# Masking the last 401 columns of the attention weights on GpSimd instead of VectorE

**Profile.** One profiled execution on the slowest core, in us unless ns is written; L12 is line 12 of the kernel. 1 busy time (PEld: TensorE's weight loads), 2 busy tenths in 40 slices (PEclk: granted clock), 3 DMA queues, 4 the chain that ended last, 5 costly groups with the idle time before them and its releaser, 6 DMA issues.

```text
span 257.9 us, 5663 instructions
## 1 busy us (share of the span) xinstructions
PE 249.1 (97%) x1632; PEld 225.6 (87%) x1641; DVE 236.4 (92%) x1016; ACT 213.6 (83%) x322; POOL 148.3 (57%) x231
## 2 busy tenths in 40 slices
PE   8999999999999999999999999999999999899975
PEld 8899999999989988999988988998898879778854
DVE  3765899999999999999999989999999999989995
ACT  2579465864549999999999989999998899799691
POOL 3366272204679537868976799187355589342712
PEclk9999999999999999999999999999999999999999
DMA  6992102000200003040180205003003133033011
GB/s 207 327 330 83 64 3 61 5 0 22 62 8 15 1 3 61 22 85 20 20 146 0 71 14 104 22 3 81 4 12 72 41 84 43 3 94 85 7 41 62
DMA packets 25456, 15.40 MB, mean 60 GB/s; under 512 B 16272, under 2 KB 24464, under 8 KB 25424
## 3 DMA queue, kind: packets, MB, share of 16 engines
q1 hardware_dynamic: 24864, 14.24, 21.0%
q0 software_dynamic: 272, 0.79, 1.3%
q10 hardware_dynamic: 288, 0.00, 0.1%
HBM read 9.77 MB, written 2.10 MB: 46 GB/s over the span
## 4 chain that ended last, share of the span: by engine, by line
PE 57%; DVE 29%; issue 5%; DMA 4%; ACT 2%; SPq 1%; DVEq 1%; ACTq 0%
PE score L265 16%; DVE cand L1777 9%; PE bank L414 7%; PE bank L273 7%; PE bank L265 7%; DVE pT_low L1762 3%; PE bank L409 3%; PE bank L410 3%; PE bank L411 3%; DVE e_all L1810 3%; PE bank L469 3%; DMA wo_T<-in_L_xattn_Wo 3%; PE bank L445 2%; DVE g_max L1998 2%; DVE best L1787 2%
## 5 line engine op out<-in xcount | busy, mean ns | idle before, releaser
L1777 DVE MAX8 cand<-s_sb 128x8 f32<-128x50 f32 (+1 forms) x512 | 65.0, 201 | 5.0 <-ACT s_sb L1255 3.5
L265 PE MATMUL score<-k_high,q_low 128*128 128x400 f32 (+1 forms) x128 | 49.4, 386 | 0.0
L265 PE MATMUL score<-k_high,q_high 128*128 128x400 f32 (+1 forms) x128 | 44.1, 345 | 0.0
L265 PE MATMUL score<-k_low,q_high 128*128 128x400 f32 (+1 forms) x128 | 44.1, 345 | 0.0
L1255 ACT ACTIVATE s_sb<-score 128x400 f32<-128x400 f32 x64 | 31.5, 508 | 12.7 <-PE score L265 7.7
L414 PE MATMUL bank<-vo,pT 128*128 128x257 f32 (+1 forms) x160 | 38.9, 381 | 0.1
L409 PE MATMUL bank<-vo_high,pT_low 128*128 128x258 f32 x128 | 38.2, 298 | 0.0
L1032 POOL TENSOR_TENSOR g<-g,b_bc 128x512 f32<-128x512 f32 x24 | 30.7, 1295 | 11.6 <-ACT g L1336 11.6
L410 PE MATMUL bank<-vo_low,pT_high 128*128 128x258 f32 x128 | 36.2, 283 | 0.0
L411 PE MATMUL bank<-vo_high,pT_high 128*128 128x258 f32 x128 | 36.1, 282 | 0.0
L414 PEld LDWEIGHTS bank<-vo,pT 128*128 128x128 f32 (+1 forms) x160 | 28.6, 190 | 4.1 <-ACT pT L1311 0.8
(11 more groups left out here) (173 smaller groups left out, 627.5 us busy)
## 6 DMA issues: line engine op xcount, KB each, us to landing
x_in<-in_x SPq DMA_DIRECT2D x16, 128.0 KB, 2.5
w_sb<-in_L_ffn_w SPq DMA_DIRECT2D x2, 1024.0 KB, 10.5
x_res<-in_x SPq DMA_DIRECT2D x16, 128.0 KB, 2.3
out<-o_sb SPq DMA_DIRECT2D x16, 128.0 KB, 2.0
ctx_sb<-in_ctx SPq DMA_DIRECT2D x3, 400.0 KB, 7.0
b_bc<-in_L_ffn_b POOLq DMA_DIRECT2D x1, 512.0 KB, 3.8
ctx_sb<-in_ctx SPq DMA_DIRECT2D x1, 401.0 KB, 7.8
w_q<-in_L_xattn_Wq SPq DMA_DIRECT2D x1, 256.0 KB, 3.1
```

The source lines that it names most:

```text
L265: ins = pe.matmul(out, a, b, start=(i == 0), stop=(i == len(steps) - 1))
L1777: ins = dve.max(cand[:, t % 2, k:CAND:PIECES], s_sb[:, t % 2, k * PIECE:end])
```

**Starting point.**

| | before |
|---|---|
| median of 3 runs | 260.4 us |
| the profiled execution | 260.87 us |
| its span | 257.9 us |
| TensorE busy | 249.1 us (97%) |
| VectorE busy | 236.4 us (92%) |
| ScalarE busy | 213.6 us (83%) |
| GpSimd busy | 148.3 us (57%) |

**Computes.**

```python
q = query @ Wq.T + bq                      # query = layernorm(x), 2048 x 256
k = mem_state @ Wk.T + bk                  # mem_state = ctx_1024, 1601 x 256
v = mem_state @ Wv.T + bv
scores = jnp.einsum('btd,bsd->bts', q, k) * scale
vals, idx = jax.lax.top_k(scores, top_k)   # top_k = 32
scores = masked.at[b_ix, t_ix, idx].set(vals)   # all others -inf
attn = jax.nn.softmax(scores, axis=-1)
ctx = jnp.einsum('bts,bsd->btd', attn, v)
x = x + ctx @ Wo.T + bo
# then x + ffn(layernorm(x)):
#   bitlinear 256 -> 1024, gelu, bitlinear 1024 -> 256
#   bitlinear: rmsnorm, rows rounded to 8 bits, weights to -1, 0, 1
```

**Change tried.** VectorE's `weigh` covers columns 0 to 1199 of `e_all`. A new GpSimd function, `mask_rest`, covers columns 1200 to 1600 in two instructions: a compare of the scores with the tile's 32nd largest into `rest_kept` (one buffer of 401 columns), and a product of `e_all` with it. The third group of transposes, which holds column 1200, waits for it as well (the fourth stands behind it on TensorE); ScalarE's copy of the fourth chunk of scores two tiles on waits for it before it overwrites `s_sb`, and the last `best_8` two tiles on before it overwrites the threshold. `mask_rest(t)` is put into GpSimd's list, and the lists of all five engines' calls are in a new order; GpSimd's is shown at its beginning, the other lists are moved about in the same way, by one or several places.

```diff
@@ -41,6 +41,7 @@
 MAGIC = 12582912.0
 PIECE = 50
 PIECES = S // PIECE
+SHARE = 3 * WIDTH
 CAND = 8 * PIECES
 
...
+        rest_found, rest_masked = sem("rest_found"), sem("rest_masked")
...
             def turn_weights(t, q):
 
                 pe.wait_ge(p_ready, t + 1)
+                if q == 2:
+                    pe.wait_ge(rest_masked, t + 1)
                 lo, hi = QUADS[q]
                 turn_blocks(("p", t, q), TURN, [(e_all[:, t % 2, b * P:b * P + (P if b < SB - 1 else S_LAST)], (b - lo) * P)
                                                 for b in range(lo, hi)])
...
                     wait_drained(pool, ("out", t - 4))
                 pool.tensor_tensor(x2b[:, t % 4, :], x2[:, t % 4, :], b2_bc[:, :], ALU.add).then_inc(x2b_ready, 1)
 
+            def mask_rest(t):
+
+                u = t % 2
+                pool.wait_ge(topk_step[u], (t // 2 + 1) * TOPK_STEPS)
+                if t:
+                    pool.wait_ge(rest_masked, t)
+                pool.tensor_scalar(rest_kept[:, :], s_sb[:, u, SHARE:S], best[:, u, ROUNDS - 1, 7:8], None,
+                                   ALU.is_ge).then_inc(rest_found, 1)
+                pool.wait_ge(rest_found, t + 1)
+                pool.wait_ge(e_ready, t + 1)
+                pool.tensor_tensor(e_all[:, u, SHARE:S], e_all[:, u, SHARE:S], rest_kept[:, :],
+                                   ALU.mult).then_inc(rest_masked, 1)
+
             def root_1(t):
...
-            load_ffn_biases()
-            residual(0)
             normalise(1, 1)
             ternary(0)
+            split_queries(1)
+            mask_rest(0)
             normalise_scale(2)
             normalise(2, 0)
-            split_queries(1)
             normalise(2, 1)
+            residual(0)
+            residual(1)
+            mask_rest(1)
+            ternary(1)
+            split_queries(2)
+            mask_rest(2)
+            residual(2)
             normalise_scale(3)
-            residual(1)
-            split_queries(2)
-            residual(2)
-            normalise(3, 0)
...
                 act.wait_ge(s_ready, t * SC + c + 1)
                 if t >= 2:
                     act.wait_ge(p_ready, t - 1)
+                    if c == SC - 1:
+                        act.wait_ge(rest_masked, t - 1)
                 act.activation(s_sb[:, t % 2, at:at + n], score[c][:, 0:n], ACT.Copy).then_inc(s_copied, 1)
 
...
@@ -1784,6 +1820,8 @@
                     dve.wait_ge(cand_ready, (t + 1) * 2 * SC)
                 else:
                     dve.wait_ge(topk_step[u], base + 2 * k)
+                if k == ROUNDS - 1 and t >= 2:
+                    dve.wait_ge(rest_masked, t - 1)
                 dve.max(best[:, u, k, :], cand[:, u, 0:DEPTH[k] * PIECES]).then_inc(topk_step[u], 1)
 
             def negate_largest(t):
...
                 u = t % 2
                 dve.wait_ge(topk_step[u], (t // 2 + 1) * TOPK_STEPS)
                 dve.wait_ge(e_ready, t + 1)
-                dve.scalar_tensor_tensor(e_all[:, u, :], s_sb[:, u, :], least_kept(t), e_all[:, u, :],
+                dve.scalar_tensor_tensor(e_all[:, u, 0:SHARE], s_sb[:, u, 0:SHARE], least_kept(t), e_all[:, u, 0:SHARE],
                                          ALU.is_ge, ALU.mult).then_inc(masked, 1)
 
...
                         dve.match_replace(s_left[:, :], best_of_all[:, :], src, LOWEST).then_inc(general_step, 1)
                     dve.wait_ge(general_step, 2 * ROUNDS)
                     dve.wait_ge(masked, t + 1)
+                    dve.wait_ge(rest_masked, t + 1)
                     dve.scalar_tensor_tensor(e_all[:, u, :], s_left[:, :], LOWEST, e_all[:, u, :], ALU.is_equal,
                                              ALU.mult).then_inc(general_step, 1)
...
```

More of the change, by code:

```diff
@@ L842, in _ @@
             turn_y2(2)
+            load_x(6)
+            turn_y2(3)
+            load_residual(8)
+            turn_counts(8)
+            turn_counts(9)
+            turn_y2(4)
+            load_residual(9)
             store(0)
[L844 to L847, removed]
+            store(1)
+            store(2)
             load_x(7)
[L849 to L853, removed]
+            store(3)
             turn_y2(5)
             turn_counts(10)
-            store(2)
+            load_residual(10)
+            load_residual(11)
+            turn_counts(11)
             turn_y2(6)
-            store(3)
+            load_residual(12)
             store(4)
-            turn_counts(11)
             turn_counts(12)
-            load_residual(11)
             turn_y2(7)
-            load_residual(12)
+            load_residual(13)
             turn_counts(13)
-            load_residual(13)
+            turn_y2(8)
             store(5)
+            load_residual(14)
             store(6)
-            turn_y2(8)
-            load_residual(14)
             turn_counts(14)
+            load_residual(15)
             turn_y2(9)
+            store(7)
             turn_counts(15)
             turn_y2(10)
-            store(7)
-            load_residual(15)
             store(8)
             store(9)
+            store(10)
             turn_y2(11)
-            store(10)
             store(11)
@@ L1083, in _ @@
             quantise_1(0, 1)
+            normalise(3, 0)
+            residual(3)
+            normalise(3, 1)
             dequant_1(0)
+            mask_rest(3)
             add_bias(0, 0)
             add_bias(0, 1)
-            residual(3)
-            normalise_scale(4)
             add_bias(1, 0)
             add_bias(1, 1)
+            keep_residual(0, 0)
+            normalise_scale(4)
             split_queries(3)
@@ L1094, in _ @@
             scales_2(0)
-            keep_residual(0, 0)
+            normalise(4, 1)
+            mask_rest(4)
+            keep_residual(0, 1)
             scales_1(1)
@@ L1099, in _ @@
             dequant_1(1)
-            keep_residual(0, 1)
+            mask_rest(5)
+            dequant_2(0)
+            residual(5)
             add_bias(2, 0)
+            keep_residual(1, 0)
             add_bias(2, 1)
-            normalise(4, 1)
-            dequant_2(0)
+            normalise_scale(5)
+            keep_residual(1, 1)
             add_bias(3, 0)
+            split_queries(4)
             add_bias(3, 1)
-            split_queries(4)
-            normalise_scale(5)
-            residual(5)
+            mask_rest(6)
+            normalise(5, 0)
             scales_2(1)
-            dequant_2(1)
-            normalise(5, 0)
+            residual(6)
+            keep_residual(2, 0)
             scales_1(2)
+            dequant_1(2)
             quantise_1(2, 0)
             quantise_1(2, 1)
-            dequant_1(2)
-            residual(6)
-            keep_residual(1, 0)
-            keep_residual(1, 1)
+            mask_rest(7)
             normalise(5, 1)
+            residual(7)
+            dequant_2(1)
             add_bias(4, 0)
@@ L1137, in _ @@
             dequant_1(3)
-            keep_residual(2, 1)
+            normalise(6, 1)
+            mask_rest(9)
+            add_bias(6, 0)
+            add_bias(6, 1)
             keep_residual(3, 0)
-            add_bias(6, 0)
-            residual(9)
-            add_bias(6, 1)
-            residual(10)
             add_bias(7, 0)
             add_bias(7, 1)
+            residual(9)
+            keep_residual(3, 1)
+            scales_2(3)
             split_queries(6)
-            scales_2(3)
-            keep_residual(3, 1)
-            normalise_scale(7)
+            residual(10)
+            mask_rest(10)
             scales_1(4)
             quantise_1(4, 0)
-            normalise(7, 0)
             quantise_1(4, 1)
             dequant_1(4)
+            normalise_scale(7)
+            normalise(7, 0)
+            keep_residual(4, 0)
+            mask_rest(11)
+            add_bias(8, 0)
+            add_bias(8, 1)
             dequant_2(3)
             normalise(7, 1)
-            add_bias(8, 0)
-            add_bias(8, 1)
             add_bias(9, 0)
             add_bias(9, 1)
+            residual(11)
             split_queries(7)
+            residual(12)
             scales_2(4)
-            residual(11)
-            keep_residual(4, 0)
-            keep_residual(4, 1)
+            mask_rest(12)
+            residual(13)
+            dequant_2(4)
             scales_1(5)
             quantise_1(5, 0)
-            residual(12)
             quantise_1(5, 1)
             dequant_1(5)
+            keep_residual(4, 1)
+            mask_rest(13)
+            keep_residual(5, 0)
             add_bias(10, 0)
             add_bias(10, 1)
+            residual(14)
             add_bias(11, 0)
-            dequant_2(4)
             add_bias(11, 1)
-            keep_residual(5, 0)
-            residual(13)
-            residual(14)
+            mask_rest(14)
             scales_2(5)
@@ L1488, in _ @@
             exp_all(4)
-            squares(0)
-            lower_weights(1)
-            take_weights(4, 0)
-            take_weights(4, 1)
```

(263 more changed lines are left out.)

646 lines of the change are left out of this document (304 added, 342 removed).

**Outcome.** The kernel now needs 1.1% more time.

The changed kernel takes 263.89 us (median of 11 runs, 262.76 to 264.97) against 260.62 us for the kernel before in the same session (11 runs): a ratio of 1.0113, with a 95% interval of 1.0089 to 1.0137. It is slower by about 2.9 us by the ratio (the two medians lie 3.3 us apart).

A forecast was written before the change was run, and what follows sets the result against it. Neither engine alone was taken to set the pace: TensorE held 57% of the chain of waits, VectorE 29%. 260.4 - 2.8 (VectorE's saving) + 0.5 (late masks) gave 258.1 us, 8 times in 10 between 254.0 and 261.8.

The forecast's parts named there:

- The work fits in GpSimd's idle time: GpSimd's added compare and product, 32 us in all, run beside VectorE's masking and fit in GpSimd's idle time.
- Half a microsecond is given back by late masks: Masks finishing late on GpSimd add about 0.5 us to the kernel's time.
- The cost of the mask on GpSimd, 2 us a tile: On GpSimd, 401 columns: product about 1.0 us, compare hardly more; some 2 us a tile, 32 us in all.
- VectorE saves 0.47 us a tile, and only its share of the chain counts, 2.8 us: VectorE's masking shrinks from 1.88 to 1.41 us a tile; counted for about six tiles, it gains 2.8 us.
- The way to end slower that was named: GpSimd's in-order masks delay biases and queries, TensorE and ScalarE wait; 0.3 us a tile, ending 262.4 us; chance of slower 0.23.

**Why the prediction was wrong.**

The forecast was 258.1 us, faster; the kernel became slower, 263.89 us against 260.62.

The main cause is that the mask runs on GpSimd. A compare and a product of 401 columns, some 2.4 us a tile and 39 us in all, stand in GpSimd's list between the scales, normalised rows and biases that ScalarE and TensorE need, and GpSimd takes its list in order. Without the mask on GpSimd, all else as in the changed kernel, the time was 0.9928 of the kernel before; with it 1.0113: the mask costs 1.85%, 4.8 us. It is the running of the two instructions and not the waiting for their result: with the same two instructions working on a private tile that nobody waits for, the ratio stayed at 1.0109 (1.0041 to 1.0177); with every wait kept and only 8 columns masked it was 0.9858 (0.9802 to 0.9915).

Point by point:

- **The work fits in GpSimd's idle time.** This step failed. The idle time was real as an average (GpSimd was busy 148.3 us of 257.9), but it lay in waits for its inputs, and from 80 to 220 us GpSimd was busy 97.2 us of 140 already. It became 119.3 of 140, and GpSimd held up the others: in one place a late bias made ScalarE's gelu wait 0.97 us, the exponential behind it in ScalarE's list came later for it, and VectorE stood idle 1.41 us ahead of masking that tile. GpSimd had waited 11.6 us for ScalarE ahead of the biases before, and waited 0.9 us after. It holds 17% of the chain that ended last, where it held none.
- **Half a microsecond is given back by late masks.** This term of the sum was mis-sized, and it had been worked out from no row: the mask on GpSimd gave back 4.8 us, and the trace names no instruction that waited for a mask.
- **The cost of the mask on GpSimd, 2 us a tile.** The product was sized rightly (1.0 forecast, 1.05 measured); the compare was taken to cost hardly more than 1.0 and took 1.31, in all 39.1 us for 32. The compare reads one tensor and is still the slower of the two, 3.3 ns a column against 2.6. Part of that is its start: on 8 columns the compare took 0.32 us and the product 0.20 in the median, so from 8 to 401 columns the compare grew by 2.5 ns a column and the product by 2.2. The Trainium skill (GPSIMD Engine Reference, section Engine selection) holds that two-input elementwise work is about twice as slow on GpSimd as on VectorE and one-input work roughly at line rate; the product agrees (2.6 ns a column, where VectorE's fused compare and product takes 1.46 us for 1200 columns, 1.2 ns), the compare does not, and the measurement decides. A scaling on GpSimd with one tensor to read took 1.98 us for 2048 columns, 1.0 ns a column, so the compare is dear although it reads one tensor.
- **VectorE saves 0.47 us a tile, and only its share of the chain counts, 2.8 us.** The saving was 0.38 us a tile (in the mean 1.883 us became 1.505). It was worth 2.9 us in the new lists (1.0039 with the whole mask on VectorE, 0.9928 with 1200 columns), which is the number forecast, and 4.6 us in the old ones (0.9824). The agreement is in part luck: the 2.8 us were worked out from the chain of the old lists, and there the saving was worth 4.6. There 0.42 us a tile (the mean with nobody masking the rest was 1.464), 6.7 us in all, brought 4.6 us: VectorE's share of 29% of the chain gave too little for what a saving on VectorE is worth. TensorE's steps on the chain may themselves have been released by earlier work of VectorE; that reason was not tested.
- **The new order of the lists.** The prediction had no term for it. With the whole mask back on VectorE the new lists took 261.58 us, 1.0039 of the kernel before: 1.0 us of the loss. With VectorE at 1200 columns and the rest masked by nobody they cost 2.7 us (0.9928 against 0.9824 in the old lists).
- **The way to end slower that was named** was GpSimd's order of work, with biases and queries behind the mask, and TensorE and ScalarE waiting for the mask, 262.4 us. Its first half came true in part: biases came late behind the masks, but GpSimd never stood idle ahead of a compare for a threshold. Its second half is refuted by the 1.0109 of the private tile that nobody waits for. The 262.4 us lay below the measured time.

The parts, taken one after the other: +1.0 us for the lists, -2.9 for VectorE's saving, +4.8 for the mask on GpSimd, together +2.9; or, with the saving first, -4.6, then +2.7 for the lists and +4.8. Both sums come out by construction, since each part is the difference of two neighbouring runs; the mask on GpSimd is the largest loss in either. For the whole difference to come from the lists, the run with the whole mask on VectorE would have had to be as slow as the changed kernel; its interval (1.0012 to 1.0066) lies below that of the change (1.0089 to 1.0137).

What stays open is how much of the 4.8 us is GpSimd's list itself and how much is GpSimd and VectorE stretching each other's instructions (below). No run had GpSimd's time without its traffic: on the private tile VectorE's count of candidates took 0.68 us in the mean, as in the changed kernel, against 0.56 without masks. For the list speaks that the other engines' waits that GpSimd's work ended came to 6.2 us in the changed kernel and to 1.0 us in the same lists without masks. For the stretching speaks VectorE's work: it was busy 233.3 us with the full masks, 229.7 with short ones and 230.1 with none. As an estimate: without masks on GpSimd, masking 1200 columns instead of all took VectorE from 235.8 us busy to those 230.1, and these 5.7 us were worth 2.9; at that rate the 3.2 us more with the full masks would be worth some 1.6 us of the 4.8.

**What to carry to other kernels.**

Before work is moved to an engine that is idle by its share of the span, look at what ends its idle time in the stretch concerned: if the engine waits for inputs and others then wait for its outputs, each microsecond put into its list can delay all that stands behind it. A 0.4 us saving on one engine bought with 2.4 us on another needs that other engine to have slack in its order of work, and not only in its sum. To tell the cost of the work from the cost of waiting for it, run the work on private data that nobody awaits, and the waits with almost no work. When lists are reordered along with a change, run the new order without the change, too: here it cost 1.0 us by itself, and 2.7 us once VectorE's masking was shorter.

**What the runs showed of the hardware.**

GpSimd and VectorE stretched each other's instructions. VectorE's count of candidates (two tensors in) took 456 to 487 ns in all sixteen tiles before; in after it took 467 to 1428 ns, 0.68 us in the mean. The masks are not alone in this: with the new lists and no mask on GpSimd it took up to 1072 ns, 0.56 us in the mean. The slowest one of after in the timeline (start, duration, instruction), VectorE's line and then GpSimd's:

```profile
163.76 1.43 DVE L1855 SCALAR_TENSOR_TENSOR cand_ge<-cand,best,cand_worth 128x256 bf16<-128x256 f32 x1
```

```profile
162.38 2.53 POOL L1050 TENSOR_TENSOR g<-g,b_bc 128x512 f32<-128x512 f32 x2
```

GpSimd's second bias began at 163.6 us, ahead of the count, and ended at 164.9; the count ended at 165.2, 0.3 us after the bias, although it takes 0.46 us alone at the least. The other way round, a compare on GpSimd beside VectorE's masking:

```profile
199.45 1.45 DVE L1848 SCALAR_TENSOR_TENSOR e_all<-s_sb,best,e_all 128x1200 f32<-128x1200 f32 x1
```

```profile
199.78 2.30 POOL L1023 TENSOR_SCALAR rest_kept<-s_sb,best 128x401 f32<-128x401 f32 x1
```

The masking ran from 199.45 to 200.90 us; the compare, issued at 199.78, took 2.30 us instead of 1.31 and ended at 202.08, about 1.2 us after the masking. The Trainium skill (SBUF — State Buffer, section SBUF: two separate sides) describes the memory port pair that the two engines share as an exclusive lock, held for a whole instruction by a VectorE instruction with two tensors in SBUF or by a GpSimd one, while the other waits. Both pairs of lines agree with that nearly: in each the second instruction ended after the first, but 0.1 to 0.2 us sooner than a full run behind it would have. The masking itself was mostly spared in the new lists: its mean was 1.463 us without masks on GpSimd and 1.505 with them. With the masks put early into the old lists it was 1.825.

Also not expected: GpSimd's compare with a per-row threshold into a float tile took 1.29 us at the least for 401 columns, more than its product of two tensors of that size (1.04 us at the least).
